# A two-layer graph kernel whose front, third pass and last stages are rearranged

### What does this kernel compute?

```python
u = par_u[0]*par_u[1]*(diag_u[:,None]*x[:nu] @ W_u) + x[:nu]
i = par_i[0]*par_i[1]*(diag_i[:,None]*x[nu:] @ W_i) + x[nu:]
e = concatenate([u, i])
h = adj @ (adj.T @ e)
L0 = layernorm(h)*gamma + beta + x
x1 = layernorm(x + L0)
hid = tanh(concatenate([x1, t]) @ W1 + b1)
XB = x1 @ B.T
L1 = hid @ W2 + b2 + adj @ XB - adj.sum(1, keepdims=True) * XB
out = layernorm(x1 + L1)
```

### What was edited?

It has six parts. In the front, VectorE makes e chunk by chunk between the first turned blocks, ScalarE and GpSimd take most of the first units' copies, the small inputs are issued by ScalarE's queue, the loads stand in another order, some idle products (`spin`) run on TensorE, and the first y is placed in unit 0 of panel 1. In every round a panel's own last two pieces are now loaded with its rows, and VectorE places two of y's eight blocks, and ScalarE and GpSimd three each where they had four. For the last panel VectorE places GpSimd's share of y too. The third pass takes x1's rows as weights in place of x1 B, the row sums are subtracted from the matrix's diagonal in the ring, and B is multiplied in at the end (`turn_g`). The MLP's result goes to a bank of its own, is turned by VectorE and placed by GpSimd. A fourth piece is loaded early, and the last chunk is normed from PSUM.

The diff's core:

```diff
+OFF_BEHIND = {1: list(range(PANELS - SLOTS, PANELS)), 3: [0], 4: [1], 5: [2, 3, PANELS - SLOTS - 1], 7: [4], 9: [5],
+              10: list(range(6, PANELS - SLOTS - 1))}
+OFF_ORDER = [panel for b in sorted(OFF_BEHIND) for panel in OFF_BEHIND[b]]
...
+TAKEN_SECOND = [("loaded", 0, 0), ("loaded", 1, 0), ("made", 0, 0), ("made", 0, 2), ("loaded", 2, 0),
+                ("loaded", 3, 0), ("made", 1, 0), ("made", 1, 2), ("made", 2, 0), ("made", 2, 2)]
...
+SPINS = {0: 6, 4: 6}
...
+Y_DVE = [(0, 2), (1, 3)]
+Y_ACT = [(0, 0), (1, 0), (1, 1)]
+Y_POOL = [(0, 3), (1, 2), (0, 1)]
...
+FIRST_DVE_BLOCKS = [(3, 3)]
+FIRST_ACT_BLOCKS = [(q, r) for q, r in BLOCKS if q ^ r >= 2]
+FIRST_POOL_BLOCKS = [(q, r) for q, r in BLOCKS if q ^ r < 2 and (q, r) != (3, 3)]
...
+EARLY = 4
...
-        xb = scratch[:, 0:CHUNKS * BANK]
...
+        g_t = ring[:, 0:CHUNKS * BANK]
+        base = e_ht
...
-        early_at = [BUFFERS * PAIR + (MADE_BUFFERS + v) * UNIT for v in range(MADE_BUFFERS)] + [(CHUNKS + 2) * BANK]
+        early_at = [BUFFERS * PAIR + (MADE_BUFFERS + v) * UNIT for v in range(MADE_BUFFERS)] + [
+            xrow_at - 2 * PIECE, xrow_at - PIECE]
...
+        def diagonal(panel, f):
+            c, t = divmod(panel, TILES)
+            at = t * GROUP + (f * HALVES + f) * P
+            if panel == PANELS - SLOTS - 1:
+                return scratch[:, early_at[c] + at:early_at[c] + at + P]
+            at += panel % SLOTS * PANEL + c * PIECE
+            return ring[:, at:at + P]
...
-            sp.dma_start(matrices_sb[:, :], matrices).then_inc(small_loaded, 16)
-            sp.dma_start(columns_sb[:, :], columns).then_inc(small_loaded, 16)
-            sp.dma_start(lines_sb[:, :], lines.partition_broadcast(P)).then_inc(small_loaded, 16)
...
-                    ahead = [] if last and u == SLOTS - 1 else PIECE_ORDER
+                    pieces = [(k, u, c) for c in PIECE_ORDER[MADES:]]
+                    if not last or u < SLOTS - 1:
+                        pieces += [(k + (u + 1) // SLOTS, (u + 1) % SLOTS, c) for c in MADE]
                     for m in range(LOADS):
                         load_rows(k, u, m)
-                        for c in ahead[m:m + 1] if m < LOADS - 1 else ahead[m:]:
-                            load_piece(k + (u + 1) // SLOTS, (u + 1) % SLOTS, c)
-            for c in PIECE_ORDER[:MADES]:
+                        for piece in pieces[m:m + 1] if m < LOADS - 1 else pieces[m:]:
+                            load_piece(*piece)
...
+            for c in MADE:
                 load_piece(0, 0, c)
-                load_rows(0, 0, PIECE_ORDER.index(c))
+            for m in range(LOADS):
+                load_rows(0, 0, m)
+            load_piece(0, 1, MADE[0])
+            load_rows(0, 1, 0)
+            for m, c in enumerate(MADE[1:], start=1):
+                load_piece(0, 1, c)
+                load_piece(0, 0, PIECE_ORDER[MADES + m - 1])
+                load_rows(0, 1, m)
             for m in range(MADES, LOADS):
-                load_rows(0, 0, m)
+                load_rows(0, 1, m)
             for c in PIECE_ORDER[MADES:]:
-                load_piece(0, 0, c)
-            for c in PIECE_ORDER:
                 load_piece(0, 1, c)
-            round_of_loads(0, first=1)
+            for c in MADE:
+                load_piece(0, 2, c)
+            round_of_loads(0, first=2)
...
-            for c in [EARLY - 1] + list(range(EARLY - 1)):
+            for c in list(range(MADE_BUFFERS, EARLY)) + list(range(MADE_BUFFERS)):
...
+            sp.dma_start(b2_sb, lines[2 * D + 5:3 * D + 5].partition_broadcast(P)).then_inc(b2_loaded, 16)
...
+                for at, (q, r) in enumerate(FIRST_POOL_BLOCKS if n < FIRST_UNITS else POOL_BLOCKS):
+                    if at == POOL_BEFORE_Y and u > 0 and v == (1 if u > 1 else 0):
...
-            place_y(PANELS)
...
-                nc.gpsimd.tensor_tensor(chunk(xrow, c), chunk(xrow, c), chunk(xrow, c),
-                                        ALU.add).then_inc(x2_step, 1)
...
-                                        ALU.add).then_inc(x2_step, 1)
...
-                nc.gpsimd.tensor_tensor(
-                    rows(product), rows(chunk(xb, c)),
-                    rowsum[:, c * ROWS8:(c + 1) * ROWS8].unsqueeze(2).to_broadcast([P, ROWS8, D]),
-                    ALU.mult).then_inc(scaled_xb, 1)
-                pool.wait_ge(scaled_xb, n + 1)
-                nc.gpsimd.tensor_tensor(chunk(xrow, c), chunk(xrow, c), product,
-                                        ALU.subtract).then_inc(base_ready, 1)
-                pool.wait_ge(base_ready, n + 1)
...
+                                        ALU.add).then_inc(x_shifted, 1)
+            for c in range(CHUNKS):
+                pool.wait_ge(mlp_turned, c + 1)
+                for q, r in BLOCKS:
+                    last = nc.gpsimd.tensor_copy(
+                        chunk(base, c)[r * QUAD:(r + 1) * QUAD, :].rearrange("p (t q s) -> p t q s", q=QUADS,
+                                                                             s=QUAD)[:, :, q, :],
+                        mlp_blocks[q * QUAD:(q + 1) * QUAD, :].rearrange("p (t r s) -> p t r s", r=QUADS,
+                                                                         s=QUAD)[:, :, r, :])
+                last.then_inc(mlp_placed, 1)
...
+            for c in range(CHUNKS):
+                nc.gpsimd.tensor_tensor(chunk(base, c), chunk(base, c), chunk(xrow, c), ALU.add).then_inc(mlp_added, 1)
...
+            act.dma_start(lines_sb[:, :], lines[0:2 * D + 5].partition_broadcast(P)).then_inc(small_loaded, 16)
+            act.dma_start(columns_sb[:, :], columns).then_inc(small_loaded, 16)
+            act.dma_start(matrices_sb[:, :], matrices).then_inc(small_loaded, 16)
...
+                    copy_ht(3)
+                    copy_ht(4)
...
-                    copy_ht(3)
-                act.wait_ge(xb_ready, b + 1)
-                nc.scalar.copy(chunk(xb, c)[:, t0 * P:t1 * P], bank_y[:, t0 * P:t1 * P]).then_inc(xb_copied, 1)
-                if b == 0:
-                    copy_ht(4)
...
-                panel = PANELS - 2 if c < EARLY else PANELS - 1
-                act.wait_ge(third_done, panel * CHUNKS + (EARLY if c < EARLY else 0) + c + 1)
-                nc.scalar.activation(chunk(e_ht, c), acc[:, c, :], ACT.Identity,
-                                     bias=b2_sb[:, 0:1]).then_inc(ut_copied, 1)
+                act.wait_ge(third_done, (PANELS - 2) * CHUNKS + (c + 1 if c < EARLY else CHUNKS + c + 1 - EARLY))
+                nc.scalar.copy(chunk(g_t, c), acc[:, c, :]).then_inc(gt_copied, 1)
...
+                for d, j in blocks:
+                    last = nc.vector.tensor_copy(y_place(d, j), y_blocks(d, j))
...
+                        place_y(k * SLOTS + u, Y_DVE)
...
+            turn_blocks(0, 0)
+            make_e(0)
+            make_e(1)
+            place(0, 0, 0, len(DVE_BLOCKS))
+            turn_blocks(0, 1)
+            make_e(2)
+            turn_blocks(0, 2)
+            place(0, 1, 0, len(DVE_BLOCKS))
+            make_e(3)
+            make_e(4)
+            place(0, 2, 0, len(DVE_BLOCKS))
+            turn_blocks(0, 3)
+            place(0, 3, 0, len(DVE_BLOCKS))
+            turn_y(1, 0)
+            place_y(1, Y_DVE)
+            turn_blocks(0, 4)
+            less_last(1)
+            turn_blocks(0, 5)
+            place(0, 4, 0, len(DVE_BLOCKS))
+            place(0, 5, 0, len(DVE_BLOCKS))
+            round_of_made(0, first=2 * MADES, turned=0)
...
+            place_y(PANELS, Y_DVE + Y_POOL)
...
+            def take_rowsums_off(panel):
+                k, u = divmod(panel, SLOTS)
+                if panel >= PANELS - SLOTS:
+                    dve.wait_ge(second_done, (PANELS - 1) * CHUNKS + 1)
+                elif panel == PANELS - SLOTS - 1:
+                    dve.wait_ge(early_landed[k], 16)
+                else:
+                    dve.wait_ge(landed[u][k], k * 16 + 16 * (CHUNKS + 1))
+                for f in range(HALVES):
+                    at = panel * HALVES + f
+                    last = nc.vector.scalar_tensor_tensor(
+                        out=diagonal(panel, f), in0=ident[:, :], scalar=rowsum[:, at:at + 1], in1=diagonal(panel, f),
+                        op0=ALU.mult, op1=ALU.add)
+                last.then_inc(rowsum_off, 1)
...
+                dve.wait_ge(x_shifted, SHIFTED.index(c) + 1)
+                nc.vector.scalar_tensor_tensor(out=z, in0=x_rows, scalar=2.0, in1=z, op0=ALU.mult,
+                                               op1=ALU.add).then_inc(gamma_step, 1)
...
+                for panel in OFF_BEHIND.get(b, ()):
+                    take_rowsums_off(panel)
...
+                dve.wait_ge(mlp_done, HALVES * (c + 1))
+                if c > 0:
+                    dve.wait_ge(mlp_placed, c)
+                nc.vector.transpose(mlp_blocks, bank_a[:, :]).then_inc(mlp_turned, 1)
+                for panel in OFF_BEHIND.get(len(BATCHES) + c, ()):
```

(150 more changed lines are left out.)

100 lines of the change are left out of this document (46 added, 54 removed).

### What does the profiler show before the change?

The page is one execution under the profiler, slowest core; times in us unless marked ns, Lnnn a source line. Parts: engine busy times, 40 slices in busy tenths (PEclk is TensorE's granted clock), DMA queues, the critical chain, the costliest instruction groups (busy, mean ns, idle before and its releaser), DMA issues.

```text
span 604.4 us, 10068 instructions
## 1 busy us (share of the span) xinstructions
PE 563.6 (93%) x3400; PEld 250.2 (41%) x3400; DVE 377.3 (62%) x688; ACT 279.0 (46%) x519; POOL 290.0 (48%) x474
## 2 busy tenths in 40 slices
PE   5359999999999999999999999899999999999993
PEld 5234444444444444444444444233433233333331
DVE  3999888888998888889888883557650000000045
ACT  2566886666678766666886663211121300000011
POOL 0566887777778777777876673700016000000023
PEclk9689999999999999999999999899999999999998
DMA  7999999999999999999999985269999999999992
GB/s 303 423 419 416 417 418 417 416 416 418 417 418 419 419 417 417 420 417 420 418 418 416 417 346 186 109 272 423 420 421 421 422 421 419 422 421 422 421 422 112
DMA packets 39053, 235.38 MB, mean 389 GB/s; under 512 B 4336, under 2 KB 4720, under 8 KB 15728
## 3 DMA queue, kind: packets, MB, share of 16 engines
q1 hardware_dynamic: 39024, 235.02, 94.7%
HBM read 233.69 MB, written 1.31 MB: 389 GB/s over the span
## 4 chain that ended last, share of the span: by engine, by line
DMA 47%; PE 45%; DVE 3%; issue 2%; POOL 1%; ACT 1%; SPq 0%; DVEq 0%; POOLq 0%
DMA scratch<-in_adj_rows 36%; PE acc L860 20%; DMA ring<-in_adj 9%; PE acc L812 9%; PE bank_a L780 6%; PE bank_v L780 6%; PE bank_y L759 1%; POOL scratch L437 1%; DMA ring<-in_x 1%; PE bank_v L901 1%; PE acc L909 1%; PE acc L752 1%; DVE e_ht L615 1%; PE bank_v L752 1%; DVE e_ht L610 1%
## 5 line engine op out<-in xcount | busy, mean ns | idle before, releaser
L437 POOL COPY scratch<-scratch 32x512 f32<-32x512 f32 x360 | 234.3, 651 | 101.8 <-DVE scratch L630 48.2
L502 ACT COPY scratch<-scratch 32x512 f32<-32x512 f32 x360 | 221.8, 616 | 20.4 <-DVE scratch L630 9.3
L812 PE MATMUL acc<-ring,y_sb 128*64 128x512 f32 x800 | 200.0, 597 | 1.2 <-DVE y_sb L661 1.2
L860 PE MATMUL acc<-ring,scratch 128*64 128x512 f32 x776 | 171.7, 597 | 2.0 <-DMA ring<-in_adj 1.4
L639 DVE COPY scratch<-scratch 32x512 f32<-32x512 f32 x240 | 145.9, 608 | 3.4
L630 DVE STREAM_TRANSPOSE scratch<-ring 128x2048 f32<-128x2048 f32 x60 | 138.6, 2311 | 5.9 <-DVE scratch L639 0.8
L780 PE MATMUL bank_v<-scratch,e_ht 128*64 128x256 f32 x800 | 101.7, 387 | 11.5 <-DVE scratch L639 7.6
L780 PE MATMUL bank_a<-scratch,e_ht 128*64 128x256 f32 x800 | 102.7, 387 | 6.2 <-DMA scratch<-in_adj_rows 5.6
L860 PEld LDWEIGHTS acc<-ring,scratch 128*64 128x64 f32 x776 | 54.4, 138 | 113.1 <-issue 104.9
L780 PEld LDWEIGHTS bank_v<-scratch,e_ht 128*64 128x64 f32 x800 | 57.1, 139 | 75.5 <-issue 34.8
L780 PEld LDWEIGHTS bank_a<-scratch,e_ht 128*64 128x64 f32 x800 | 57.3, 139 | 72.9 <-issue 38.6
(11 more groups left out here) (67 smaller groups left out, 202.6 us busy)
## 6 DMA issues: line engine op xcount, KB each, us to landing
ring<-in_adj SPq DMA_DIRECT2D x177, 1024.0 KB, 17.6
scratch<-in_adj_rows SPq DMA_DIRECT2D x80, 512.0 KB, 15.6
scratch<-in_adj SPq DMA_DIRECT2D x3, 1024.0 KB, 4.8
ring<-in_x SPq DMA_DIRECT2D x1, 1280.0 KB, 5.7
out_rows<-scratch SPq DMA_DIRECT2D x5, 256.0 KB, 2.0
scratch<-in_x SPq DMA_DIRECT2D x1, 1024.0 KB, 4.8
scratch<-in_x SPq DMA_DIRECT2D x1, 256.0 KB, 2.6
columns_sb<-in_columns SPq DMA_DIRECT2D x1, 181.5 KB, 5.6
```

The source lines that it names most:

```text
L437: last = nc.gpsimd.tensor_copy(quadrant_column(made_unit(n), r, q), quadrant_column(blocks_of(n), q, r))
L502: last = nc.scalar.copy(quadrant_column(made_unit(n), r, q), quadrant_column(blocks_of(n), q, r))
L812: last = pe.matmul(acc[h * D:(h + 1) * D, c, :], y_sb[:, f * D:(f + 1) * D], piece(u, c, f, h), start=first and f == 0, stop=False, skip_g ...
L860: last = pe.matmul(acc[h * D:(h + 1) * D, c, :], weights[:, f * D:(f + 1) * D], early_piece(c, f, h) if early else piece(u, c, f, h), star ...
```

### What were the times without the change?

| | |
|---|---|
| median of three runs | 604.66 us (603.42 to 605.24) |
| the profiled execution's own time | 606.29 us |
| its span | 604.4 us |
| busy: TensorE, VectorE, GpSimd, ScalarE | 563.6, 377.3, 290.0, 279.0 us |
| queue of the large loads | 235.02 MB, 94.7% of 16 engines' span |
| read from memory over the span | 233.69 MB, 389 GB/s |
| chain that ended last | DMA 47%, TensorE 45%, VectorE 3%, issue 2% |

### What did the forecast say?

Two streams of loads, in pass 1 and the third pass, were taken to bound the kernel, with the DMA resting between them. Savings of 8, 5, 2.5 and 2.5 us sum to 18, giving 587 us, range 580 to 598.

### Faster or slower?

Change in run time: -1.0%.

The changed kernel takes 598.54 us (median of four runs, 596.04 to 601.07) where the kernel before took 604.95 us beside it (603.42 to 606.84). The ratio is 0.9899, with an interval of 0.9871 to 0.9927: faster by 1.0%, or 6.4 us, against 18 us forecast. The profiled execution took 599.06 us and its span is 597.3 us, 7.1 us less than the span before.

What follows compares the result with a forecast made beforehand.

Steps and rivals of the forecast that it cites:

- The earlier front would bring the last y 8 us forward: Pass 1: panel 1's rows load sooner, TensorE starts steadily up to 10 us earlier; last y at about 369.5, 8 us less.
- The third product would start 5 us sooner behind the last y: Turn to third pass: no second turn of x1 or product with B, no GpSimd doubling slowing VectorE; 5 us less.
- The fourth early piece saves 2.5 us: Third pass: loading a fourth piece early takes 1 MB, 2.5 us at 421 GB/s, off the second stream.
- one chunk fewer at the end saves 2.5 us: End of the kernel: one chunk's statistics left where two stood one behind the other; 2.5 us less.
- VectorE's two more copies for each y, the named way to a slower kernel: Pass 1: waits might carry a panel to 18.6 us, costing 21 us, time about 607 us; chance of slower 0.06.

### Why was the prediction wrong?

The prediction had the direction right and its size wrong: 587 us with a range of 580 to 598, and 598.54 us measured. It added four terms to 18 us: 8 for an earlier last y, 5 at the turn to the third pass, 2.5 for a shorter second stream of loads and 2.5 at the end. Two of them failed. The main cause of the 6.4 us gained is the turn, where the third product starts 15.4 us behind the last y before and 9.4 after; the main cause of what is missing is the last y, which came 1.0 us later and not 8 us sooner. (Three details of the prediction are off: from 377.91 to its 369.5 is 8.4 us, 21 us over 587 is 608, and the VectorE operation of 1.33 us that it calls an addition is the multiplication by gamma.)

*The earlier front would bring the last y 8 us forward.* This is the step that failed. It held that TensorE's steady work could begin up to 10 us sooner and that TensorE would then end close behind the loads. TensorE's unbroken work began at 40.9 us instead of 42.1. The first y did come 4.9 us sooner (40.3 for 45.2 us), the second only 0.8 us (63.0 for 63.8), and the last 1.0 us later (378.9 for 377.9). The stream of loads sets the pace: from the eighth y to the seventeenth both kernels take 17.55 us a panel, which is what a panel's loads (5 of 1 MB and 4 of 512 KB) take at the measured 418 GB/s. The kernel before was late at first, went at 17.2 us a panel, and had caught up with the stream by the eighth y; the changed one went at the stream's pace from the second y on, and most of its lead was gone by then. The prediction had named the stream as the bound and still credited the lead.

The stream in fact lost time. After the first four loads of rows the queue of the loads waited 18.1 us, until 24 us, for the first row buffer to be used, with only one piece issued behind those rows; it ran dry, at 283 instead of 421 GB/s from 20 to 30 us. With two more pieces issued ahead of that wait, and nothing else changed, the last y came 3.3 us sooner (375.6) and the kernel took 595.62 us. With the old front, order of loads and places of y under the new rest, the last y came at 377.7 and the kernel took 597.52 us. So the new front had no share in the gain as it stood; with the hole in the loads filled it is worth about 2 us, not 8.

Nor did TensorE end close behind the stream. The loads of pass 1 end at about 362 us before and 365 after, and the last y is ready about 16 and 14 us behind them: 2 us closer, where the prediction needed 7. By the traces the last y is ready 16 us behind the last but one in both kernels (16.5 before, 16.0 after), a panel's work of TensorE with a break of about 1 us at its end. It stayed between 15.9 and 16.7 us in every run, with the old front and the new. What could shorten it was not tried.

*The third product would start 5 us sooner behind the last y.* This term held: 6.0 us, and it is the main cause of the measured gain. The prediction gave the missing turn of x1 and product with B as its first reason, and GpSimd's additions as its second. The runs weigh them otherwise. The turn and the product put back alone cost 1.1 us. With GpSimd's share of the last y and its doublings put back as well, on the kernel with the hole filled, the start moved 4.4 us, the first reload came 5.1 us later, and the time rose 7.0 us, from 595.62 to 602.58 (5.7 us between the two traced executions). GpSimd's work was not put back alone. An estimate from the run with both: there x1 is normed 11.1 us behind the last y, and the third product, which takes x1's rows as weights, cannot start before that, so GpSimd's work alone would have moved it from 9.4 to about 11.1, by 1.7 us. The rest of the 4.4 us would then need both: TensorE waits in the midst of its products only where it must turn x1 there and GpSimd has made x1 late. The last 1.6 us of the 6.0 are the lower clock of the kernel before, by the traces: from the turn of x1 to the third product it takes 4.8 us (388.5 to 393.3) at a granted clock of 0.50, the lower level of 1.2 GHz, and the run with both put back takes 2.6 us at 1.00 for the same products, after x1 had come 0.6 us later behind the last y. The first reload then follows the third product by 3.0 us before and by 2.1 in that run and in the changed kernel. Why the clock fell in the kernel before, after TensorE had waited 2.74 us for x1, and not in the run with both, after 3.31 us, stays open.

The slowing is seen on single operations: VectorE's addition or multiplication of 128 x 128 takes 0.29 us alone and up to 1.33 us while GpSimd adds tiles of 512 columns in 1.04 to 1.27 us. The Trainium skill says in "SBUF — State Buffer", in the section on SBUF's two separate sides, that the port pair these two engines share "is an exclusive lock, not a bandwidth split". This trace agrees: in the kernel before, the multiplication that began at 383.63, 0.10 us into a GpSimd operation, took 1.32 us, and one that began at 383.06, with 0.39 us of GpSimd's left, took 0.54; both ended 0.15 us behind GpSimd's operation, so they waited it out and were not stretched by a share.

*The fourth early piece saves 2.5 us, and one chunk fewer at the end saves 2.5 us.* Together they brought 1.2 us: from the first reload's issue to the end the kernel before takes 208.1 us and the changed one 206.9. The piece held: by the traces the last load ends 195.3 us behind the first reload's issue before and 192.9 after. The end failed: from there to the end of the span it takes 12.8 us before and 14.0 after, 1.2 us more instead of 2.5 less. The prediction counted one chunk's statistics behind the last product; there are still two, at 588.9 and 591.2 us. The loads run out sooner, while each chunk still takes VectorE 2.95 us; and VectorE first waits for panel 14's fourth piece, to take the row sums off its diagonal, while the first chunk has lain ready in PSUM since 576.9 us. So all five chunks' statistics stand in a row from 579.4 us, and VectorE works without a break to the last of them. With the row sums of panel 14 left out, on the kernel with the hole filled, the end is 1.5 us shorter by the trace, counted from that panel's first product; the time, 594.95 us, does not show it. With this wait moved behind the first chunk, the kernel took 599.66 us: TensorE then waited 2.27 us for the row sums, which took 1.97 us beside GpSimd.

*VectorE's two more copies for each y, the named way to a slower kernel.* They cost nothing that shows: from 200 to 330 us VectorE is busy for 113.47 of 130 us, 113.98 before, and filling the hole alone moved the last y by the full 3.3 us that the hole had cost.

### What carries over to other kernels?

Where a stream of loads paces a stage, count what a change does to the stream and not to the engines that follow it: of an engine's head start of 5 us nothing was left at the end of the stage while the loads ran dry behind a wait, and about 2 us once they ran on; two loads issued before that wait were worth 3 us. Time at a turn between two stages is found in the engine whose result the turn waits for, and in what its neighbour does meanwhile; the removed steps behind that result, put back alone, cost 1.1 us of the 6.0 gained. When a stream is shortened, look at what was hidden beneath its tail.

### What did the runs show of the hardware that was not expected?

Small loads issued by ScalarE's queue beside the stream of 1 MB pieces landed late: the weights, 128 KB, took 12.4 us for 5.4 us in the kernel before, where they were issued ahead of the pieces, and the first product that needs them started at 14.1 us instead of 10.1. The input x, 1.25 MB, took 7.3 us for 5.7 us. Whether the other queue or the place in the order did it was not isolated.

Two VectorE operations of 128 x 128 on a piece in the ring took 0.61 us with GpSimd idle and 1.97 us beside it, so an order of work that looks free on VectorE's own timeline can cost TensorE 2.27 us. Not every operation pays: in the kernel before, a subtraction of 128 x 128 that reads one input from PSUM took 0.27 us at 382.75, in the midst of a GpSimd addition (382.41 to 383.45).
